# Where the mixer's keys are made in a graph transformer layer, the spacing of its node groups, and the rows that empty slots read

**Trace summary.** The page is one execution under the profiler, slowest core; times in us unless marked ns, Lnnn a source line. Parts: engine busy times, 40 slices in busy tenths (PEclk is TensorE's granted clock), DMA queues, the critical chain, the costliest instruction groups (busy, mean ns, idle before and its releaser), DMA issues. The chain is left out here.

```text
span 2169.3 us, 30058 instructions
## 1 busy us (share of the span) xinstructions
PE 1602.1 (74%) x8230; PEld 1065.5 (49%) x8230; DVE 1361.4 (63%) x4055; ACT 670.3 (31%) x2201; POOL 1022.5 (47%) x1024
## 2 busy tenths in 40 slices
PE   6577886147778677765448798888978885599996
PEld 6455662124445444443324464655646554466654
DVE  8797779447777778668456646467464668632322
ACT  2223430044746547455300111112111122233332
POOL 3001210377777777730377755456455510055553
PEclk9799997566776767667757787878978877599998
DMA  4212210244444444440545433434334433733332
GB/s 120 74 56 79 97 63 1 88 122 123 123 140 122 131 134 123 139 52 20 190 139 162 142 96 114 116 89 133 96 113 116 95 36 107 256 62 57 54 57 30
DMA packets 112588, 220.38 MB, mean 102 GB/s; under 512 B 30943, under 2 KB 73102, under 8 KB 112302
## 3 DMA queue, kind: packets, MB, share of 16 engines
q0 software_dynamic: 53952, 133.20, 25.6%
q1 hardware_dynamic: 45224, 72.14, 9.6%
q10 hardware_dynamic: 13254, 13.12, 2.0%
HBM read 190.85 MB, written 28.47 MB: 101 GB/s over the span
## 5 line engine op out<-in xcount | busy, mean ns | idle before, releaser
L949 POOL DMA_INDIRECT rows_h<-table,src_col x840 | 828.2, 986 | 606.2 <-PE ps_o L1253 216.9
L1253 PE MATMUL ps_o<-rows_h,to_dst 128*128 128x260 f32 (+1 forms) x1680 | 639.3, 504 | 130.3 <-DVE acc L1098 65.5
L1098 DVE TENSOR_TENSOR acc<-acc,ps_o 128x260 f32 (+1 forms) x840 | 355.2, 423 | 254.7 <-PE ps_o L1253 200.2
L1253 PEld LDWEIGHTS ps_o<-rows_h,to_dst 128*128 128x128 f32 x1680 | 357.1, 241 | 290.2 <-issue 143.5
L1158 ACT ACTIVATE rows_h<-rows_h 128x64 f32<-128x64 f32 x1260 | 301.9, 332 | 0.0
L1080 DVE TENSOR_SCALAR to_dst<-iota_row,dst_col,weight 128x128 f32<-128x128 f32 x420 | 141.7, 353 | 18.9 <-issue 11.8
L1914 POOL DMA_INDIRECT out<-add,into_i x56 | 88.4, 1578 | 106.5 <-DVE add L2071 92.6
L1074 DVE TENSOR_SCALAR to_dst<-iota_row,dst_col 128x128 f32<-128x128 f32 x420 | 121.3, 302 | 15.4 <-issue 11.0
L1513 ACT ACTIVATE mix_gT<-ps_up,mix_b_col 128x512 f32<-128x512 f32 (+1 forms) x56 | 36.0, 643 | 238.8 <-PE ps_up L1605 238.8
L2193 PE MATMUL ps_xt<-ffn_w,add 128*128 x224 | 108.1, 605 | 0.7 <-ACT add L2121 0.7
L1605 PE MATMUL ps_up<-mix_hnT,mix_w 128*128 128x512 f32 (+1 forms) x224 | 107.4, 607 | 0.0
(11 more groups left out here) (507 smaller groups left out, 2713.3 us busy)
## 6 DMA issues: line engine op xcount, KB each, us to landing
dst_b<-dst_row SPq DMA_DIRECT2D x28, 960.0 KB, 5.3
rows_h<-table,src_col POOLq DMA_INDIRECT x840, 2.9
lo_b<-lo_row SPq DMA_DIRECT2D x20, 640.0 KB, 4.0
ffn_w<-in_L_ffn_W SPq DMA_DIRECT2D x2, 4096.0 KB, 21.2
mix_xg<-xn_rows ACTq DMA_DIRECT2D x12, 514.0 KB, 4.3
table<-tabrow POOLq DMA_DIRECT2D x25, 130.0 KB, 2.6
table<-tabrow SPq DMA_DIRECT2D x25, 129.0 KB, 2.4
xn_rows<-by_run POOLq DMA_DIRECT2D x5, 642.5 KB, 5.0
```

Of the source, the lines that this page charges most:

```text
L949: pool.indirect_dma_start(rows[:, t % ROWS, :], None, table, bass.IndirectOffsetOnAxis(k["src_col"][:, t:t + 1], 0)).then_inc(gathered[t / ...
L1098: dve.tensor_tensor(at, at, ps_o[t % OUTS][:, 0:W], ALU.add).then_inc(S["added"], 1)
L1253: pe.matmul(ps_o[t % OUTS][:, 0:W], to_dst[:, t % RING, :], rows[:, t % ROWS, :], start=True, stop=True).then_inc(S["summed"], 1)
```

**Starting point.**

| what | value |
|---|---|
| time, median of 3 runs | 2175.32 us (2171.88 to 2176.18) |
| the profiled execution: time, span | 2171.07 us, 2169.3 us |
| TensorE busy | 1602.1 us (74%) |
| VectorE busy | 1361.4 us (63%) |
| ScalarE busy | 670.3 us (31%) |
| GpSimd busy | 1022.5 us (47%) |
| gathers of edge rows, GpSimd | 840, 828.2 us |
| aggregation matmuls, TensorE | 1680, 639.3 us |
| additions to `acc`, VectorE | 840, 355.2 us |

**Computes.**

```python
def _gat(x, src, dst, W, a_src, a_dst, b, heads, ch, concat):
    h = (x @ W).reshape(n, heads, ch)
    e = leaky_relu((h * a_src).sum(-1)[src] + (h * a_dst).sum(-1)[dst], 0.2)
    w = exp(e - segment_max(e, dst)[dst])
    alpha = w / segment_sum(w, dst)[dst]
    out = segment_sum(h[src] * alpha[:, :, None], dst)
    return (out.reshape(n, -1) if concat else out.mean(axis=1)) + b

def mixer(x, ...):                       # 8 heads, DH = 32, KR = 4, FF = 1024
    xm = (layernorm(x) @ Wx + bx)        # split in heads
    q = softmax(xm @ Wq, axis=-1)
    k = softmax(xm @ Wk, axis=-2)        # over all nodes
    attn = q @ (k.T @ (xm @ Wv)) @ Wo + bo
    fx = attn + x
    return gelu(layernorm(fx) @ W1 + b1) @ W2 + b2 + fx

xn = layernorm(x)
x = x + gat2(relu(layernorm(gat1(xn)))) + mixer(xn)      # gat1: 4 heads of 64; gat2: 1 head of 256
x = x + experts(layernorm(x))                             # 8 experts, top 2
```

**Change tried.** The keys (scaling, softmax over the nodes, key sums, the folding into `ko`) move to a class `MixerKeys` that has a slot at every fifth tile of layer 1, at the same slot numbers as before (tile 5 × slot), with weights and scratch in buffers of their own; `mix_qk` and `mix_ko` live on into layer 2. In layer 2 the groups begin at tile 8, every 58 tiles, and the pieces of the feed-forward part are four tiles apart instead of three. To make room in PSUM, layer 1 takes the bank layout and the steps of `prepare` that layer 2 had: with STEP now 14 instead of 19, most steps stay at the same tile, while the comparison `match` comes at tile 14 of a run instead of 19, and the lookups `find` at tiles 15 to 19 instead of 21 to 25. Empty slots get a source row of their own lane (24 × lane) instead of row 1562; for that, 0 is kept free among the source numbers in the sort. One `acc` serves both layers. The bodies of the key slots are unchanged on VectorE.

```diff
-        with ExitStack() as layer:
-            acc = alloc(layer)("acc1", [P, NT, C + HEADS1])
+        acc = g("acc", [P, NT, C + HEADS1])
+        with ExitStack() as layers:
+            mix = alloc(layers)
+            k["mix_qk"], k["mix_ko"] = mix("mix_qk", [P, NT, QKS]), mix("mix_ko", [QK + 1, C])
             edge_layer(nc, a, 1, HEADS1, C + HEADS1, k, k["ed1"], acc, table1, alloc, sems, dst_row, side, mixed)
             between_layers(nc, a, k, acc, alloc, sems, table2)
-        with ExitStack() as layer:
-            acc = alloc(layer)("acc2", [P, NT, C + 2])
-            edge_layer(nc, a, 2, 1, C + 2, k, k["ed2"], acc, table2, alloc, sems, dst_row, side, mixed)
-            experts(nc, a, k, acc, alloc, sems, mixed, out)
+            edge_layer(nc, a, 2, 1, C + 2, k, k["ed2"], acc[:, :, 0:C + 2], table2, alloc, sems, dst_row, side, mixed)
+        experts(nc, a, k, acc, alloc, sems, mixed, out)
...
+        above, vacant = (spare[:, x * 512:x * 512 + TILES] for x in range(2))
+        own_row = sb("own_row", [P, 1])
...
+                own.did(dve.tensor_scalar(own_row[:], iota_col[:], float(N // P), -float(MID), ALU.mult, ALU.add))
...
-                own.did(dve.tensor_scalar(src16[:], src_raw, -float(MID), None, ALU.add))
-                own.settle()
+                own.did(dve.tensor_scalar(far[:], src_raw, float(MID), None, ALU.is_ge))
+                link(dve.tensor_scalar(src16[:], src_raw, -float(MID), None, ALU.add))
+                link(dve.tensor_tensor(src16[:], src16[:], far[:], ALU.add))
...
-                own.did(dve.tensor_scalar(k["src_col"][:], ps_src[:, 0:TILES], float(MID), None, ALU.add))
+                own.did(dve.tensor_scalar(above[:], ps_src[:, 0:TILES], 0.0, None, ALU.is_gt))
+                own.did(dve.tensor_scalar(vacant[:], ps_src[:, 0:TILES], 0.0, own_row[:, 0:1], ALU.is_equal, ALU.mult))
+                own.settle()
+                link(dve.scalar_tensor_tensor(above[:], ps_src[:, 0:TILES], float(MID), above[:], ALU.add, ALU.subtract))
+                link(dve.tensor_tensor(k["src_col"][:], above[:], vacant[:], ALU.add))
...
         if wide:
-            ps_x, ps_ed, ps_s, ps_m = pt("ps_x"), pt("ps_ed"), pt("ps_s"), pt("ps_m")
-            ends_l, ends_r = ps_s[0:1, 0:KH], ps_s[0:1, P:P + KH]
-            in_l, in_r, ps_scale = ps_s[0:KH, 2 * P:2 * P + 1], ps_s[0:KH, 2 * P + 1:2 * P + 2], ps_s[:, 2 * P + 4:2 * P + 4 + H]
-            at_x, at_find, at_ends, at_carry, at_most, at_scale = 1, 2, 3, 5, 7, 10
-            at_max, at_chain, at_join, at_logits, at_old = 2, 4, 6, 8, 9
-            mixer = None
+            ps_run, ps_ed = pt("ps_run"), pt("ps_ed")
+            m, z = P, P + KH
+            mixer = MixerKeys(nc, a, k, sb, s, pt, side)
         else:
             ps_run = pt("ps_run")
             m, z = P + 3 * K, P + 3 * K + KH
-            ps_x, ps_ed, ps_m = ps_run, ps_run[:, P:m], ps_run[:, m:z]
-            ends_l, ends_r = ps_run[0:1, 0:KH], ps_run[0:1, m:z]
-            in_l, in_r, ps_scale = ps_run[0:KH, z:z + 1], ps_run[0:KH, z + 1:z + 2], ps_run[:, z + 2:z + 2 + H]
-            at_x, at_find, at_ends, at_carry, at_most, at_scale = 6, 1, 8, 10, 12, 15
-            at_max, at_chain, at_join, at_logits, at_old = 7, 9, 11, 13, 14
+            ps_ed = ps_run[:, P:m]
             mixer = Mixer(nc, a, k, sb, s, pt, side, mixed)
+        ps_x, ps_m = ps_run, ps_run[:, m:z]
+        ends_l, ends_r = ps_run[0:1, 0:KH], ps_run[0:1, m:z]
+        in_l, in_r, ps_scale = ps_run[0:KH, z:z + 1], ps_run[0:KH, z + 1:z + 2], ps_run[:, z + 2:z + 2 + H]
...
+        at_x, at_find, at_ends, at_carry, at_most, at_scale = 6, 1, 8, 10, 12, 15
+        at_max, at_chain, at_join, at_logits, at_old = 7, 9, 11, 13, 14
         STEP = K - 1 - at_scale
...
-                    if mixer and c == 0:
+                    if c == 0:
                         mixer.sp_loads(sp)
...
-                if mixer:
-                    mixer.dve_start(dve)
+                mixer.dve_start(dve)
...
-                        if mixer and i < K:
+                        if i < K:
                             mixer.dve_slot(dve, own, t)
...
+class MixerKeys:
+
+
+
+    EVERY = 5
+
+    def __init__(self, nc, a, k, sb, s, pt, side):
...
+        self.wx, self.wv, self.wo = (sb("mix_" + n, [P, CC, C])[:] for n in ("wx", "wv", "wo"))
+        self.u, self.mask, self.A = (sb("mix_" + n, [QK, C])[:] for n in ("u", "mask", "A"))
...
+        bank = pt("ps_up")
+        self.up, self.dn = (bank[:, 0:C], bank[:, C:2 * C]), (pt("ps_dn"),)
...
-    def dve_slot(self, dve, own, t):
+    def dve_slot(self, dve, own, tile):
+        t, between = divmod(tile, self.EVERY)
+        if between:
+            return
...
+    def act_slot(self, act, tile):
+        t, between = divmod(tile, self.EVERY)
+        if between:
+            return
+        S = self.S
+
+        def load_xn(g, y):
+            ts = self.groups[g]
+            act.dma_start(self.xg[:, y, 0:len(ts), :],
+                          self.side["xn"][ts[0] * P:(ts[-1] + 1) * P, :].rearrange("(t p) c -> p t c", p=P)).then_inc(self.xn_in[y], 16)
+        if t in (8, 9):
+            load_xn(t - 8, t - 8)
+        if t == 22:
+            act.wait_ge(S["less"], 1)
+            act.activation(self.qk[:].rearrange("p t n -> p (t n)"), self.qk[:].rearrange("p t n -> p (t n)"), ACT.Exp).then_inc(S["exp"], 1)
+        for g in range(2, len(self.groups)):
+            if t == 22 + 3 * g:
+                act.wait_ge(S["summed"], g - 1)
+                load_xn(g, g % 2)
+
+        def copy(dst, src, name):
+            act.activation(dst, src, ACT.Copy).then_inc(S[name], 1)
+        for turn, when in enumerate((48, 54, 60)):
+            if t == when:
+                act.wait_ge(S["a_turned"], turn + 1)
+                copy(self.AT[:].rearrange("p c q -> p (c q)"), self.up[0][:, 0:CC * QK], "at")
+        if t == 57:
+            act.wait_ge(S["prod"], 2)
+            copy(self.A, self.up[1][0:QK, 0:C], "a")
+        if t == 63:
+            act.wait_ge(S["prod"], 3)
+            copy(self.ko[0:QK, :], self.up[1][0:QK, 0:C], "ko")
+
+
+    def act_end(self, act):
+        act.wait_ge(self.S["ko"], 1)
+
+    def pe_slot(self, pe, tile):
+        t, between = divmod(tile, self.EVERY)
+        if between:
+            return
+        S, k, qk, up, dn = self.S, self.k, self.qk, self.up, self.dn
+        ident = k["ident"]
+        if t == 16:
+            pe.wait_ge(S["kmax"], 1)
+            pe.transpose(up[0][0:QK, 0:P], self.kmax[:], ident[:]).then_inc(S["kmax_turned"], 1)
+        if t == 20:
+            pe.wait_ge(S["diag"], 1)
+            pe.matmul(up[1][:, 0:QK], k["ones"][0:QK, :], self.diag[:], start=True, stop=True).then_inc(S["kmax_b"], 1)
+        for g, tiles in enumerate(self.groups):
+            if t == 25 + 3 * g:
+                pe.wait_ge(S["ek"], 1)
+                pe.wait_ge(self.xn_in[g % 2], 16 * (g // 2 + 1))
+                for i, tile in enumerate(tiles):
+                    last = pe.matmul(dn[0][0:QK, 0:C + 1], qk[:, tile, QK:QKS], self.xg[:, g % 2, i, :], start=tile == 0, stop=tile == NT - 1)
+                last.then_inc(S["summed"], 1)
+
+        def turn(n):
+            pe.wait_ge(S["a"], n)
+            for c in range(CC):
+                last = pe.transpose(up[0][:, c * QK:(c + 1) * QK], self.A[:, c * P:(c + 1) * P], ident[0:QK, 0:QK])
+            last.then_inc(S["a_turned"], 1)
+
+        def product(n, w):
+            pe.wait_ge(S["at"], n)
+            for c in range(CC):
+                last = pe.matmul(up[1][0:QK, 0:C], self.AT[:, c, :], w[:, c, :], start=c == 0, stop=c == CC - 1)
+            last.then_inc(S["prod"], 1)
+        if t == 47:
+            turn(1)
+        if t == 50:
+            pe.wait_ge(S["w_in"], 16 * self.loads)
+            product(1, self.wx)
+        if t == 53:
+            turn(2)
+        if t == 56:
+            pe.wait_ge(S["blk_in"], 16 * MH)
+            product(2, self.wv)
+        if t == 59:
+            turn(3)
+        if t == 62:
+            product(3, self.wo)
+
+
+
+class Mixer:
+
+
+
+    BEGIN, PITCH, SPACE = 8, 58, 4
+    LAST = 27 + SPACE * (FM - 1) + 2
+
+    def __init__(self, nc, a, k, sb, s, pt, side, mixed):
...
+        self.qk, self.ko = k["mix_qk"], k["mix_ko"]
+        self.qT = sb("mix_qT", [QK + 1, GT * P])
...
-            if step == 50:
+            if step == self.LAST:
...
-            if 25 <= step < 25 + 3 * FM and (step - 25) % 3 == 0:
-                f = (step - 25) // 3
+            if 25 <= step < 25 + self.SPACE * FM and (step - 25) % self.SPACE == 0:
+                f = (step - 25) // self.SPACE
...
-            if 24 <= step < 24 + 3 * FM and (step - 24) % 3 == 0:
-                f = (step - 24) // 3
+            if 24 <= step < 24 + self.SPACE * FM and (step - 24) % self.SPACE == 0:
+                f = (step - 24) // self.SPACE
...
-            if 27 <= step < 27 + 3 * FM and (step - 27) % 3 == 0:
-                f = (step - 27) // 3
```

(190 more changed lines are left out.)

99 lines of the change are left out of this document (2 added, 97 removed).

**Outcome.** Run time went up by 0.81%.

| | time, median | range |
|---|---|---|
| before | 2173.6 us | 2171.54 to 2176.18 |
| after | 2192.07 us | 2184.13 to 2196.99 |

The ratio of after to before is 1.0081, with a 95% interval of 1.0046 to 1.0116: about 18 us slower. The profiled execution of after has a span of 2182.4 us.

A forecast was written before the change was run, and what follows sets the result against it. The prediction took TensorE as the nearest bound in layer 2 and gathers as setting layer 1's pace. It summed 32 - 10 + 4 + 7 - 3 = 30 us won, for 2144 us, range 2112 to 2168.

The forecast's parts named there:

- the lookups move ahead of the wait for the turned logits, which shortens the chain of a run: 4 us back: Layer 1: destination-logit lookups placed ahead of the wait for the turned logits shorten each run's chain, giving 4 us back.
- Keys in layer 1: most should hide, 10 us lost: Layer 1: keys, about 27 us of TensorE and 20 of VectorE, mostly hide on engines busy 73%; 10 us lost.
- The strongest way to slower: Layer 1: key operations add all 45 us to a full chain, layer 2 wins only 30: about 2190 us; slower 0.08.
- The keys out of layer 2 give 30 us, the wider spread 0 to 15: Layer 2: 66 tiles at 1.65 against 1.2 us win some 30; groups over 58 tiles up to 15 more; 32 counted.
- The price of a bare tile: Layer 2: a tile without keys or groups costs 1.2 to 1.25 us, from the last tiles and GpSimd's 1.26.
- Spread rows 7 us back, 3 us lost in the sort: End of layer 1: empty slots reading different rows give back 7 us of a 7.4 us gather wait; extra sort operations cost 3.
- long before: Last run of layer 1: it waited 7.4 us for gathers that GpSimd was said to have issued long before.
- the sum (2144 us): Whole kernel: terms 32 - 10 + 4 + 7 - 3 = 30 us won, predicted time 2144 us; faster 0.87.

**Why the prediction was wrong.**

**Main cause.** The change moved the five lookups of destination logits of each run in layer 1 ahead of the turn of the next run's logits (`x_flat`) on TensorE. With the old order of these steps put back, and all else of the change kept, the kernel took 2140.9 us instead of 2192.1, 1.5% faster than before (ratio 0.9853). With the new order alone put into the kernel before, it took 2200.4 us (1.0136). With only the lookups put back late and VectorE's comparison left early it took 2144.1 us (0.989). (The kernel before took 2170.8 us beside the first two of these runs and 2168.5 beside the third.)

**The step that failed: "the lookups move ahead of the wait for the turned logits, which shortens the chain of a run: 4 us back".** The sign was wrong: in place of 4 us back, the order cost 30 us by itself and some 50 with the rest of the change. Before, TensorE reached the turn early and waited there, 62.2 us over 13 runs; the lookups came later, in the gaps that the chain leaves TensorE while VectorE scans and copies. After, the five lookups stand in TensorE's queue before the turn. Each is 0.8 to 1.0 us of matmuls, some with an idle stretch before it, where the code loads block numbers, and the first also waits for VectorE's comparison, which stands only one tile earlier. In the run prepared from 954 us of the span on, the five were 4.3 us of matmuls and 3.8 us of idle time before them (2.9 of it before the first), 8.1 us together, where the mean wait that they were to fill had been 62.2 / 13 = 4.8 us. `x_flat` was ready at 956.6 us and was turned at 964.2. The chain behind the turn shrank only from 13.8 to 12.1 us, since the lookups had run mostly where TensorE otherwise waits for VectorE. In the kernel before with only the new order, TensorE's wait for `x_flat` fell from 62.2 to 3.9 us, but its waits ahead of the lookups rose from 8.7 to 52.1 us and those for VectorE inside the chain from 10.3 to 51.4. From weights to weights, a run went from 39.2 us on average to 41.1 to 42.3 in the changed kernel where it held no keys. With only the new order, layer 1 lost 33.5 us. Most of this could have been read from the trace before: five lookups of 0.8 us and their loads are as long as the wait, and where they stood, the chain's own gaps took them almost for nothing. With the comparison moved three tiles earlier still, and the lookups left ahead of the turn, the kernel took 2175.2 us (ratio 1.0022): 13 of the 50 us, by the ratios, were the wait for the comparison.

That TensorE's work can't pass the waiting lookups agrees with the Trainium skill, "PSUM — Partial Sum Buffer", section "Engine vs sequencer instructions": matmuls start and complete in program order. Here the turn, whose data was ready at 956.6 us, ran at 964.2, behind the lookups. The Trainium skill, "DMA: Bandwidth & Descriptors", section "Latency and other measured facts", gives a `tensor_load` a floor of about 600 ns; each lookup here begins with a load of block numbers, and TensorE's idle time before its matmuls was 0.45 us in two of the five of that run and none in two more, where matmuls of the tile ahead were still running; no run here measures the load alone.

**"Keys in layer 1: most should hide, 10 us lost".** It holds under the old order: with the old order and the keys, layer 1 took 508.9 us from first to last weights, against 503.3 us in the kernel before with spread rows and no keys, so 5.6 us. Under the new order it fails. Layer 1 took 561.2 us after and 543.3 us in the kernel before with the new order alone, so the keys cost about 18 us (by difference, with the shared bank and the spread rows in it; no run isolates the keys). The spread rows hardly enter there: with the new order alone, the last `x_flat` waited for no gather. The slack in which the keys hide is largely TensorE's wait for `x_flat`: under the old order it was 62.2 us before, 54.6 with the spread rows alone and 43.0 with the keys as well, and the new order had already spent it. The strongest way to slower that was named (the key operations add to an already full chain, 2190 us) came near the time by luck, not by its cause: keys alone did not do it.

**"The keys out of layer 2 give 30 us, the wider spread 0 to 15".** The sum was about right and the split wrong. Layer 2, from first to last weights, went from 679.6 us to 650.7 in the kernel with the old order put back in layer 1 (643.3 in the changed kernel, with the same layer 2). With the keys out and the groups left where they were it took 664.3 us, so about 15 us came with the keys out (the spread rows among them) and 14 with the spread of the groups. The price of a bare tile, 1.2 us, was read from the last tiles of the layer, for which all gathers had been made. The first tiles measured 1.40 us without keys: a gather takes GpSimd 1.29 us there, and the next run's `x_flat` waited up to 30.5 us for them to land. At that price 66 tiles give 66 × (1.65 - 1.40) = 16.5 us instead of 30. (The 109 us before are for 66 tiles, as in the sum, and not for 64: by 64 a tile would be 1.70 us.)

**"Spread rows 7 us back, 3 us lost in the sort".** About right: put into the kernel before alone, spread rows gave 5.9 us net (ratio 0.9966) where 4 were forecast, and the wait of the last `x_flat` fell from 7.39 to 1.41 us. That GpSimd had issued these gathers "long before" was not so: the last were issued at some 946 us, 9 us before `x_flat`.

Had the lookups stayed late, the sum (2144 us) would have been within 4 us of what that kernel took (2140.9), in part by luck: the keys out of layer 2 gave half of what was forecast, and the spread of the groups made up for it.

**What to carry to other kernels.**

When an instruction is moved ahead of a wait in an in-order queue, compare its whole length (loads of addresses, its own waits for another engine) with that wait, run by run; and ask what it ran beside where it stood, since work in the gaps of another engine's chain can be almost free, as the lookups were here. A wait can be promised to one thing only: if new work is to hide in it, moving old work into it as well spends it twice. Unused slots of a gather should read different rows.

**What the runs showed of the hardware that was not expected.**

Gathers whose empty slots all read one row of HBM are slow: in 30 us around the last gathers of layer 1, a packet of the gather queue took 0.56 us, and 0.15 us when the empty slots read rows of their own lanes, at a similar number of packets (451 and 516). GpSimd's own time for a gather did not change (986 and 987 ns mean in the kernel before and in the changed one), so it shows only in the DMA share and in who waits for the landing.

A shared PSUM bank cost nothing that could be seen: with the old order, layer 1 ran its small matmuls and VectorE's scans through one bank instead of three and took 508.9 us, keys included, against 503.3 us in the kernel before with spread rows, which has banks of their own and no keys there. So the bank and the keys together cost 5.6 us; no run parts them.
